# A DLRM tower on one core: sixteen turned slots, 64-row transposes and layers in the ring of T, one product per inner slot, paired sums

### What does this kernel compute?

```python
# 2048 rows, 32 fields, 64 wide; P = 496 pairs; everything float32
e = jnp.stack([tbl_f[ids[:, f]] for f in range(32)], axis=1)       # 32 gathers
z = jnp.einsum('bne,hne,bnh->bn', e[:, ROW_IDX], kernel, e[:, COL_IDX])
h = jnp.concatenate([z, dense_ctx], axis=1)                        # 2048 x 512
h = jnp.maximum(h @ W_top1 + b_top1, 0.0)                          # 512 -> 512
h = jnp.maximum(h @ W_top2 + b_top2, 0.0)                          # 512 -> 256
y = h @ W_top3                                                     # 256 -> 1
```

### Which lines change?

The order now has 16 turned slots, 8 cross, and as before 4 first and 4 second; turned slots and sums share the columns of psZ, which has two banks now, and the dense inputs go into z with one load. A burst of sums takes four turned slots instead of two. The inner slots (first, second) are laid out so that one VectorE product covers each. VectorE sums two upright slots with one instruction, with shares of 6 or 7 pairs of each slot. psE is gone: a transpose or a layer (a "turn") takes a place in the ring of T and works with pairs of 64-row matmuls, one into each bank; a layer is split into two halves, with the next slot's products between them. prod has 6 places instead of 4, prod_t 8 instead of 6.

```diff
-SHARED_RING = 4
-TURNED_RING = 6
-BURST = 2
-SUM_LAG = 5
+SHARED_RING = 6
+TURNED_RING = 8
+BURST = 4
+SUM_LAG = (5, 6, 6, 7)
+REDUCE_LAG = (1, 2, 2, 1, 2, 1, 2, 1)
 ORDER = ("first second",
-         "turned0 cross0 turned0 cross0 first second",
-         "turned0 cross1 turned1 cross0 turned0 cross1 cross1 cross0 first second",
-         "cross0 turned1 cross2 turned0 cross1 turned2 cross0 turned1 turned2 cross0 turned1 turned2 first second")
+         "cross0 turned0 turned0 cross0 first second",
+         "turned0 turned1 cross0 cross1 turned0 turned1 turned0 turned1 first second",
+         "turned0 cross1 turned2 cross0 cross1 turned2 turned0 turned1 turned2 turned0 cross1 turned2 first second")
-DVE_SHARE = {16: 7, 12: 5}
+DVE_SHARE = {"cross": 6, "first": 7, "second": 7}
...
-        psE = ctx.enter_context(nc.psum_tensor("psE", [P, BANK], F32))
-        psZ = ctx.enter_context(nc.psum_tensor("psZ", [P, BANK], F32))
+        psZ = ctx.enter_context(nc.psum_tensor("psZ", [P, 2, BANK], F32))
...
+            def free_place(at):
+                if at >= T_RING:
+                    x = ring[at - T_RING]
+                    if x >= 0:
+                        pe.wait_ge(mult_done, x + 1)
+                    else:
+                        pe.wait_ge(turn_out, -x)
+            def transpose_rows(o, source):
+                for x in (0, 1):
+                    rows = slice(x * D, x * D + D)
+                    last = nc.tensor.matmul(o[:, x, :], source[rows], ident[rows, rows], is_transpose=True, start=True, stop=True)
...
+            def layer(part, banks, half, w, source, blocks):
+                for k in range(blocks):
+                    for x in (0, 1):
+                        rows, to = slice(x * D, x * D + D), x ^ part
+                        last = nc.tensor.matmul(banks[:, to, 0:half], w(k)[rows], source(k)[rows, to * half:(to + 1) * half],
+                                                start=(part == 0 and k == 0), stop=(part == 1 and k == blocks - 1))
...
+                for n, what, *use in turns_by.get(at - 1, []):
+                    if n in layers:
+                        change_over(n, what, *use)
...
-                if n == 0:
-                    pe.wait_ge(dve_reduced, len(UPRIGHT) * t + LAST_MIXED + 1)
-                    pe.wait_ge(act_reduced, len(UPRIGHT) * t + LAST_MIXED + 1)
-                    pe.wait_ge(dense_in[t % 2], 16 * (t // 2 + 1))
-                    for k in (0, 1):
-                        nc.tensor.matmul(psZ[:, k * P:(k + 1) * P], z[:, t % 2, (ZB + k) * P:(ZB + k + 1) * P], ident[:, :],
-                                         is_transpose=True, start=(k == 0), stop=False)
...
                 elif kind == "first":
-                    nc.vector.tensor_tensor(p[:, :, 0:6, :], ts[:, :, 0:6, :], twice(2, 8), ALU.mult)
-                    last = nc.vector.tensor_tensor(p[:, :, 6:8, :], ts[:, :, 6:8, :], twice(6, 8), ALU.mult)
+                    rights = right[:, 4:8, :].rearrange("p f h -> p (f h)").unsqueeze(1).broadcast_to([P, 4, 4 * D])
+                    last = nc.vector.tensor_tensor(place(t, s).rearrange("p (k m) -> p k m", k=4),
+                                                   T[:, s_ring(t, s), :].rearrange("p (k m) -> p k m", k=4), rights, ALU.mult)
                 else:
-                    nc.vector.tensor_tensor(p[:, :, 0:4, :], ts[:, :, 0:4, :], twice(4, 8), ALU.mult)
-                    last = nc.vector.tensor_tensor(p[:, :, 4:6, :], ts[:, :, 4:6, :],
-                                                   right.rearrange("p (k f) h -> p f k h", k=2)[:, 1:3, :, :], ALU.mult)
+                    rights = bass.AP(right.tensor, right.offset, [list(right.ap[0]), [D, 2], [4 * D, 2], [1, 3 * D]])
+                    last = nc.vector.tensor_tensor(p.rearrange("p x (k m) h -> p x k (m h)", k=2),
+                                                   ts[:, :, 0:6, :].rearrange("p x (k m) h -> p x k (m h)", k=2), rights, ALU.mult)
...
+            def reduce(t, some):
+                k, at = share(t, some[0]), Z_COLUMNS[some[0]][0]
...
+                nc.vector.tensor_reduce(bass.AP(to.tensor, to.offset, [list(to.ap[0]), [by, len(some)], [1, k]]), p, AX_X, ALU.add).then_inc(dve_reduced, 1)
```

More of the change, by code:

```diff
@@ L69, in plan, with bank_of, placed @@
             elif word == "first":
-                slots.append(((word, h, h, GS - 1),
-                              [[(f[x], j) for j in f[2:8]] + [(f[4 + x], j) for j in f[6:8]] for x in (0, 1)]))
+                slots.append(((word, h, h, GS - 1), [[(i, j) for i in (f[x], f[x + 2]) for j in f[4:8]] for x in (0, 1)]))
             else:
                 slots.append(((word, h, h, GS - 1),
-                              [[(f[2], j) for j in f[4:8]] + [(f[0], f[1]), (f[4], f[5])],
-                               [(f[3], j) for j in f[4:8]] + [(f[3], f[2]), (f[7], f[6])]]))
-    return slots
+                              [[(f[i + 4 * k], f[j + 4 * k]) for k in (0, 1) for i, j in ((2, 1), (0, 2), (0, 3))],
+                               [(f[i + 4 * k], f[j + 4 * k]) for k in (0, 1) for i, j in ((1, 0), (3, 1), (3, 2))]]))
+    return slots
+def bank_of(kind, x):
+    return 1 - x if kind == "second" else x
+def placed(kind, halves):
+    return halves[1] + halves[0] if kind == "second" else halves[0] + halves[1]
 def runs(pairs):
@@ L87, in runs, with z_columns @@
     return out
[L90 to L98, removed]
+def z_columns(slots):
+    at, k, columns = 0, 0, []
+    for (kind, *_), halves in slots:
         n = len(halves[0]) + len(halves[1])
         if kind == "turned":
-            k = turned.index(s)
             columns.append([2 * P + q % 2 * P + q // 2 * QUAD + 2 * k + j for q in range(n // 2) for j in (0, 1)])
-        elif n == 2 * GF and len(pieces) >= n:
-            columns.append(pieces[:n])
-            pieces = pieces[n:]
+            k += 1
         else:
@@ L108, in z_columns @@
             at += n
-    assert at == 2 * P and not pieces
-    return columns, dense_at
+    return columns, list(range(at, 2 * P))
 def dlrm_tower(nc, dense, ids, tables, W1, b1, W2, b2, W3, KT, out):
@@ L132, in dlrm_tower @@
     assert sorted(sum(Z_COLUMNS, DENSE_AT)) == list(range(KC * P))
[L133 to L137, removed]
+    assert 2 * len(TURNED) == QUAD and len(TURNED) % BURST == 0 and len(UPRIGHT) % 2 == 0 and SHARED_RING % 2 == 0
     FIRST_BLOCK = 1 + max(n for n, s in enumerate(UPRIGHT) if Z_COLUMNS[s][0] < P)
@@ L150, in dlrm_tower, with reduces_of @@
     MLP_OF = {t: x for x, tiles in enumerate(MLPS) for t in tiles}
+    REDUCES = [[tuple(UPRIGHT[n:n + 2]) for n in range(0, len(UPRIGHT), 2)] for t in range(TILES)]
+    REDUCES[-1][-1:] = [(s,) for s in UPRIGHT[-2:]]
+    reduces_by = {}
+    for t in range(TILES):
+        for n, some in enumerate(REDUCES[t]):
+            lag = REDUCE_LAG[n] if t < TILES - 1 else 1
+            reduces_by.setdefault(NS * t + some[-1] + lag, []).append((t, some))
+    def reduces_of(n):
+        t, n = divmod(n, len(UPRIGHT))
+        return sum(map(len, REDUCES[:t])) + sum(UPRIGHT.index(some[0]) < n for some in (REDUCES[t] if t < TILES else []))
     upright_at = {(t, s): len(UPRIGHT) * t + n for t in range(TILES) for n, s in enumerate(UPRIGHT)}
@@ L167, in unit_of @@
         return next(n for n, unit in enumerate(UNITS[t]) if stack in unit)
[L170 removed]
+    turns = []
     for n, unit in enumerate(UNITS[0]):
         g, a = unit[0] // GS, unit[0] % GS
[L173 removed]
+        turns.append((first_right[g] + g * a - 1, "tr", 0, n))
     for t in range(1, TILES):
         for g in range(GROUPS):
[L176 removed]
+            turns.append((NS * t + TR_STEP[g], "tr", t, g))
@@ L177, in dlrm_tower @@
     for t in range(TILES - 1):
-        uses.append((NS * (t + 1) + Z_STEP, "z", t, 0))
+        turns.append((NS * (t + 1) + Z_STEP, "z", t, 0))
     for x, tiles in enumerate(MLPS[:-1]):
         for (what, m), at in (LAST_STEP if tiles[-1] == TILES - 2 else MLP_STEP).items():
-            uses.append((NS * (tiles[-1] + at[0]) + at[1], what, x, m))
-    uses.sort(key=lambda x: x[0])
-    ordinal = {use[1:]: n for n, use in enumerate(uses)}
+            turns.append((NS * (tiles[-1] + at[0]) + at[1], what, x, m))
@@ L184, in dlrm_tower @@
+    turns.sort(key=lambda x: x[0])
+    turn_at = {use[1:]: n for n, use in enumerate(turns)}
     for x, tiles in enumerate(MLPS[:-1]):
[L185 to L190, removed]
+        order = [turn_at["z", t, 0] for t in tiles] + [turn_at["l1", x, m] for m in range(M1)]
+        order += [turn_at["l2", x, m] for m in range(M2)] + [turn_at["l3", x, 0]]
+        assert order == sorted(order) and (x == 0 or turn_at["l2", x - 1, M2 - 1] < turn_at["l1", x, 0])
@@ new lines, in dlrm_tower @@
+    layers = [n for n, (_, what, *_) in enumerate(turns) if what not in ("tr", "z")]
+    assert all(later[0] > turns[n][0] for n in layers for later in turns[n + 1:n + 2])
+    turns_by = {}
+    for n, (at, *use) in enumerate(turns):
```

(137 more changed lines are left out.)

124 lines of the change are left out of this document (50 added, 74 removed).

### What does the profiler show before the change?

One profiled execution on the slowest core, in us unless ns is written; L12 is line 12 of the kernel. 1 busy time (PEld: TensorE's weight loads), 2 busy tenths in 40 slices (PEclk: granted clock), 3 DMA queues, 4 the chain that ended last, 5 costly groups with the idle time before them and its releaser, 6 DMA issues.

```text
span 971.3 us, 22701 instructions
## 1 busy us (share of the span) xinstructions
PE 829.2 (85%) x7316; PEld 521.3 (54%) x7316; DVE 744.7 (77%) x966; ACT 739.3 (76%) x5655; POOL 488.5 (50%) x527
## 2 busy tenths in 40 slices
PE   3267999888988999989988888989898888898898
PEld 2134556454555655556555555646555554555566
DVE  1158797887778788788877887887877878788686
ACT  0258897868878787987877888787887968788785
POOL 7845555554555555555555555555555554555100
PEclk9999999999999999999999999999999999999999
DMA  4820000000000000101000000000000000000000
GB/s 126 265 82 21 19 22 20 20 21 20 21 20 18 21 21 19 22 19 21 19 21 19 21 19 19 21 21 21 19 19 20 22 20 18 21 21 20 8 1 1
DMA packets 29048, 28.36 MB, mean 29 GB/s; under 512 B 15609, under 2 KB 16642, under 8 KB 28930
## 3 DMA queue, kind: packets, MB, share of 16 engines
q0 software_dynamic: 16384, 16.81, 7.7%
q1 hardware_dynamic: 12546, 10.11, 3.5%
HBM read 26.87 MB, written 0.01 MB: 28 GB/s over the span
## 4 chain that ended last, share of the span: by engine, by line
PE 52%; DVE 22%; issue 15%; ACT 6%; another core or an unknown queue 4%; POOL 1%; DMA 0%; DVEq 0%; POOLq 0%
PE T L581 21%; PE T L570 15%; DVE prod L465 8%; PE psZ L601 6%; PE psE L529 6%; ACT prod L390 5%; DVE prod_t L443 5%; DVE z L479 4%; PE psE L517 2%; DVE prod L470 2%; DVE prod L471 1%; DVE prod L468 1%; DVE prod L467 1%; POOL E L327 1%
## 5 line engine op out<-in xcount | busy, mean ns | idle before, releaser
L390 ACT ACTIVATE prod<-prod 128x64 f32<-128x64 f32 x2744 | 657.3, 243 | 86.3 <-DVE prod L465 49.6
L327 POOL DMA_INDIRECT E<-tbl,idx x512 | 483.0, 943 | 415.0 <-DVE prod_t L443 148.4
L390 ACT ACTIVATION_READ_ACCUMULATOR prod<-prod 128x1 f32 x2744 | 519.3, 189 | 9.4 <-issue 9.0
L581 PE MATMUL T<-kst,eT 64*128 64x512 f32 (+5 forms) x1920 | 358.4, 481 | 65.5 <-issue 33.9
L443 DVE TENSOR_TENSOR prod_t<-T,eT 128x1024 f32<-128x1024 f32 x192 | 234.0, 1219 | 123.5 <-remote 71.7
L570 PE MATMUL T<-eT,kst 64*128 64x128 f32 x3072 | 237.5, 288 | 47.6 <-issue 30.2
L570 PEld LDWEIGHTS T<-eT,kst 64*128 64x128 f32 x3072 | 204.9, 192 | 134.4 <-issue 71.3
L581 PEld LDWEIGHTS T<-kst,eT 64*128 64x128 f32 x1920 | 170.0, 192 | 168.5 <-issue 91.3
L465 DVE TENSOR_TENSOR prod<-T,E 128x1024 f32<-128x1024 f32 x192 | 232.5, 1216 | 22.9 <-PE T L581 14.6
L479 DVE TENSOR_REDUCE z<-prod 128x7 f32<-128x448 f32 (+2 forms) x320 | 187.0, 585 | 0.0
L361 ACT ACTIVATE eT<-psE 128x512 f32<-128x512 f32 (+1 forms) x73 | 39.3, 538 | 112.5 <-PE psE L517 68.5
(11 more groups left out here) (43 smaller groups left out, 117.9 us busy)
## 6 DMA issues: line engine op xcount, KB each, us to landing
E<-tbl,idx POOLq DMA_INDIRECT x512, 2.4
kst<-K_T SPq DMA_DIRECT2D x28, 256.0 KB, 2.8
w<-W_top SPq DMA_DIRECT2D x1, 1024.0 KB
kst<-K_T SPq DMA_DIRECT2D x4, 192.0 KB, 2.9
w<-W_top SPq DMA_DIRECT2D x1, 512.0 KB
z<-dense_ctx SPq DMA_DIRECT2D x16, 8.0 KB
idx<-ids SPq DMA_DIRECT2D x1, 240.0 KB
y_out_dram<-y SPq DMA_DIRECT2D x7, 1.0 KB
```

Source lines behind the costliest of these rows:

```text
L327: nc.gpsimd.indirect_dma_start(out=E[:, u, f, :], out_offset=None, in_=tables[f], in_offset=bass.IndirectOffsetOnAxis(ap=idx[:, t, f:f + 1 ...
L390: last = nc.scalar.activation(x, x, ACT.Copy, accum_out=z[:, t % 2, Z_COLUMNS[s][m]:Z_COLUMNS[s][m] + 1])
L581: last = nc.tensor.matmul(T[:, s_ring(t, s), x * BANK + m * D:x * BANK + (m + w) * D], eT[rows, t % 2, i // 2, :], kst[rows, at + m * D:at ...
```

### How fast was the old version?

| | before |
|---|---|
| median of three runs | 976.26 us |
| profiled execution, time | 973.16 us |
| its span | 971.3 us |
| PE busy | 829.2 us (85%) |
| DVE busy | 744.7 us (77%) |
| ACT busy | 739.3 us (76%) |
| POOL busy | 488.5 us (50%) |
| granted TensorE clock, mean | 0.982 |

### Faster or slower?

Slower: a run takes 6.5% more time than it did.

The changed kernel took 1039.94 us (median of ten runs, 1036.4 to 1042.41) against 976.02 us for the kernel before on the same chip: a ratio of 1.0649, 95% interval 1.0628 to 1.0670. It is slower by 64 us, and lies outside the predicted range.

What follows compares the result with a forecast made beforehand. The prediction took TensorE to bound the kernel: 1.8 us more work a tile against idle time shrinking from 7 to about 4 us, net -1.2 us over 16 tiles, about -19 us: 957 us, 8 times in 10 between 928 and 995.

Steps and rivals of the forecast that it cites:

- the prediction's sum: Whole kernel: 1.8 us more TensorE work a tile against idle time from 7 to about 4; net -1.2 us a tile.
- the other side: Ring of T: turns hold places and stall the products, about 1,040 us, or 995 with half hidden; slower given 0.31.
- TensorE bounds the kernel: Two steady tiles: TensorE busy 105 of 120 us, VectorE and ScalarE about 96; only its 7 us idle a tile can be won.
- VectorE's relief shrinks TensorE's idle time from 7 to 4 us a tile: TensorE's waits for VectorE's products: 4.8 us less VectorE work a tile, bursts of four and larger rings cut them.
- TensorE's work grows by 1.8 us a tile, counting nearly in full: TensorE, per tile: sums +2.0 us, layers in 64-row form +1.2, transposes -1.4; net about +1.8 us.
- The largest term: TensorE's sums: four more turned slots make two more bursts of 1.00 us, +2.0 us a tile.
- Bursts of four loosen the order: Order of TensorE and VectorE: bursts of four, with rings of six and eight, help cut TensorE's idle time to about 4 us.
- A turn holds one of three places: Ring of T: held until ScalarE empties it; 0.5 us stall at each of 8 turns a tile, about 1,040 us; slower 0.31.

### Why was the prediction wrong?

**The main cause.** The turns (transposes and layers), with the form and the place that they were given, account for most of the loss; the prediction's sum put this at nothing and kept it as the other side. The change also moved their steps (the slot after whose products they are issued): the four transposes of a tile stand at steps -2, 0, 0 and 16, counted from its first slot, before at -4, -2, 4 and 15, and the layers moved too. On one chip the changed kernel took 1.060 of the kernel before. With the turns put back into a bank of their own, in 128-row form, each layer in one piece, and at their old steps, and the rest of the change kept (but for the second bank of psZ), it took 1.011: 4.9 of 6.0 points, about 47 us. Own bank and old form alone, at the new steps, came to 1.051 on another chip, so they gave back about one point and the old steps some 3.9 more. With bursts of two instead of four the split was different (three chips): 1.052 in the ring, 1.027 in the own bank, 1.008 at the old steps as well. The old steps inside the ring were not tried, so how much the bank and the steps would do without the other is open, and the bank alone is understated, as two transposes at one step then wait for ScalarE in the same bank (10.3 us of TensorE).

How the turns cost the time is shown only in part. The trace shows a transpose and a burst of four (the sums of four turned slots, issued together) between the products of slots 30 and 31, two transposes at once right after slot 0, and a ring of only three places of T for all of these products and turns. VectorE's idle time ahead of its 64 products of the second slots, 1 and 31 among them (the number behind the second bar), in the changed kernel, with own bank and old steps, and in the changed kernel with bursts of two:

```profile
L507 DVE TENSOR_TENSOR prod<-T,E 128x768 f32<-128x768 f32 x64 | 61.3, 957 | 101.6 <-PE T L641 60.7
L506 DVE TENSOR_TENSOR prod<-T,E 128x768 f32<-128x768 f32 x64 | 61.0, 954 | 52.4 <-PE T L637 35.5
L507 DVE TENSOR_TENSOR prod<-T,E 128x768 f32<-128x768 f32 x64 | 61.1, 954 | 55.7 <-remote 27.8
```

The first two, of one chip, differ by 49 us, as much as the times. But the third kernel, on another chip, whose turns stand in the ring at the new steps, has little of this wait and still took 1.052: the wait then stands elsewhere. From the end of VectorE's product of slot 30 to that of slot 31 it takes 4.5 us on average in the changed kernel, 2.3 us with own bank and old steps, and 1.7 us in the third (from the starts and lengths of VectorE's products in twelve tiles of the middle). And of the 2.2 us between the first two 1.5 are made up just before, at slot 29: from slot 28 to slot 31 the changed kernel loses 0.9 us of the 3.4 us that a tile takes longer, and the rest is spread over the tile. So the gap at the end of the tile is the plainest place of the loss and not the bulk of it. The Trainium skill, "Perfetto Trace Analysis", section Optimization Strategy, says that the same gap repeating on the engine that should be saturated can mean that SBUF or PSUM has too few places. On TensorE such a gap does repeat, 12 waits of up to 2.5 us for VectorE's products of second slots; no run gave the ring more places, so that this is the reason is not shown.

**TensorE bounds the kernel: half right.** It was the busiest engine (105 of 120 us), but its idle time was taken for something that a lighter VectorE would give back.

**VectorE's relief shrinks TensorE's idle time from 7 to 4 us a tile: the step that failed.** The sums shrank as forecast, from 187.0 to 129.6 us, 11.7 to 8.1 us a tile; VectorE's busy time, in which overlapping records count once, fell by 40.6 us, 2.5 us a tile, about half of the 4.8 forecast. But TensorE's idle time rose, from 142 to 195 us over the run (span less busy). In the kernel before, VectorE's sums cut to an eighth took 122 us of VectorE's busy time away (744.7 to 623.2) and the kernel was no faster, 1.015 of its time. The rows showed that TensorE waits for VectorE; they did not show that it waits for VectorE's load. As the timelines read, it waits where a long piece of TensorE's own work, with a ring of three, has left VectorE without products and the two then go step by step; that reading was not tested by itself.

**TensorE's work grows by 1.8 us a tile, counting nearly in full: mis-sized.** TensorE's busy time grew by 13.3 us over the run, 0.8 us a tile. The largest term, 2.0 us a tile for the sums of four more turned slots, is worth 0.4 us: with these sums left out of a version with own bank and bursts of two, at the new steps, the time fell by 5.8 us, not 32.

**Bursts of four loosen the order: wrong, and only in company.** With turns at the new steps in their own bank, bursts of two instead of four gave 2.4 points (1.051 to 1.027, on two chips); with turns in the ring about one; at the old steps 0.3, within the noise. Bursts of four and the turns at the new steps cost more together than the two taken singly; that it is their standing in one gap between products is a reading of the timeline.

**A turn holds one of three places: named, with 1,040 us as its time, and given too small a chance.** The time came out at 1039.9. That the number fits so well is in part luck: it rests on 1.8 us a tile of added work, of which 0.8 were measured, and on a stall of 0.5 us at each of eight turns that no trace shows turn by turn. That the loss is spread over the tile, 3.4 us of it on the chip where the turns were put back, does fit such a price.

**Not the cause, and what stays open.** The largest new wait, 31 us ahead of the layers' second halves, explains little: with each layer in one piece it was gone, and the ratio was still 1.056, against 1.060 and 1.065 for the changed kernel on two other chips. TensorE's waits inside bursts for nothing that the profile names (1.6 us before, 20.2 us after) do not decide it either: with own bank, old steps and bursts of two they were 19.5 us, and the kernel took 1.008 of the kernel before. The lower granted clock (0.959 in the profile against 0.982) may be a part. By these means the profiled run stood about 85 us at the lower of the two levels and the kernel before about 35 us; as work there takes about twice as long (last section), at most about 25 of the 64 us could be the clock's, by this estimate. In the trace after, the clock fell less than 0.7 us before the end of five of the seven waits of over 2.2 us ahead of a layer's second half, so this is not apart from the waits, and no run separates the two. About one point that stays with the old steps and the own bank was not divided further.

### What carries over to other kernels?

Before pricing a lighter engine, ask whether the engine that waits for it waits for its load or for its place in the order; shortening that engine's work alone in the kernel before settles it in one run. When auxiliary work moves into a ring that paces the main work, count what stands between two neighbouring products (burst, transpose, layer) against what the ring holds, step by step, over the whole tile: the sum of the work did not tell the time here, and neither did the longest gap, which bursts of two cut from 4.5 to 1.7 us for about one point of six. And undo changes in pairs before ruling a part out, since here two reversals of about one point each gave 3.4 to 3.8 together.

### What did the runs show of the hardware that was not expected?

TensorE stood up to 2.6 us ahead of the second half of a layer, for the sign of its own first half, 31.2 us in 19 waits; a second profile of the same kernel has 19.3 us in 10 such rows. One of the longest, TensorE's first half, the next slot's products and the second half:

```profile
548.74 1.06 PE L595 MATMUL T<-zT,w 64*128 64x128 f32 x16
549.63 1.06 PE L641 MATMUL T<-kst,eT 64*128 64x64 f32 x16
553.29 2.08 PE L595 MATMUL T<-zT,w 64*128 64x128 f32 x16 [2.60 <-remote]
```

and VectorE:

```profile
553.43 0.96 DVE L507 TENSOR_TENSOR prod<-T,E 128x768 f32<-128x768 f32 x1 [2.88 <-remote]
```

VectorE, which waits for the products issued between the two halves, starts 0.14 us after TensorE: not one sign was late but both. What held them was not found. The two halves are the same work: the first took 1.06 us at a granted clock of 1.00 (2.4 GHz), the second, after the wait, 2.08 us at 0.50 (1.2 GHz). The mean granted clock differed between the kernels (0.982 in the profile of the kernel before, 0.959 in that of the changed kernel, 0.991 with own bank, old steps and bursts of two), yet among ten runs of the changed kernel, with means of 0.931 to 0.954, the time stayed within 1036 to 1042 us in no order with it. And shorter sums on VectorE made the kernel before 1.5% slower; why is open.
